# Zero-filled contraction rows and a new order of steps in a two-layer vision kernel

### What is the reference?

```python
pooled = x.reshape(Bb, Cc, n, K, n, K).sum(axis=(3, 5))          # 16x16 patches
h = einsum('bcij,ce->bije', pooled, channel_weights)             # then cls token in front
h = h + causal_attention(layernorm(h), w_attn, b_attn, w_proj, b_proj)
z = layernorm(h)
probs = softmax(z @ Wg.T + bg); top_w, top_idx = top_k(probs, 2)
hw = (einsum('td,erd->ter', z, A) + ba) * combine[:, :, None]
delta = (einsum('ter,eor->to', hw, Bm) + combine @ bb) * SCALING
qkv = z @ Wqkv.T + bqkv + delta
h = h + attention(qkv) @ Wproj.T + bproj                          # no mask here
```

### What was edited?

Matmuls that contracted fewer rows than their row group or the array has now contract all of them, the added rows holding zeros on at least one side. Scores 1 go from 14 and 17 rows to 32 in each of four row groups; keys 1 from 14 to 32; raw and shifted scores 2 from 96 and 104 to 128; the second half of the values from 69 to 128; `gram` from 13 to 128, the h0 part of projection 1 from 14 to 128; the router's second half from 65 to 128; the bias part of queries, keys and values 2 from 104 to 128. The zeros are written once: by VectorE (`gram_w`, `stack_pads` over both stacks, `tails`), GpSimd (`p1` of attention 1) and ScalarE (`rb`, `h0_w`). No output column is added or taken away. All numbers of `PLAN` and most of `SLOTS` are new, so every engine's order differs.

```diff
-pe.matmul(place(step, i)[0:k1 - k0, SL * x:SL * x + T], key(i, h, KR)[:, k0:k1], query(i, h, KR)[:, queries:T],
+pe.matmul(place(step, i)[0:k1 - k0, SL * x:SL * x + T], key(i, h, 128)[:, k0:k1], query(i, h, 128)[:, queries:T],
...
-    pe.matmul(banks_of[:, j, pitch * x:pitch * x + nk], ptn[i % 2][RG * j:RG * j + NQ, q0:q1],
-              keys[i % 2][RG * j:RG * j + NQ, t, 0:nk], start=(x == 0), stop=False)
+    pe.matmul(banks_of[:, j, pitch * x:pitch * x + nk], ptn[i % 2][RG * j:RG * j + RG, q0:q1],
+              keys[i % 2][RG * j:RG * j + RG, t, 0:nk], start=(x == 0), stop=False)
...
-    rows = slice(RG * j, RG * j + NQ + HT)
+    rows = slice(RG * j, RG * j + RG)
...
-    va[n][0:T1, 1, n * (4 * t + j), :], p1[n][0:T1, 4 * t + j, :], start=False, stop=True)
+    va[n][:, 1, n * (4 * t + j), :], p1[n][:, 4 * t + j, :], start=False, stop=True)
...
-    w_scores[r:r + NQ, t, :], ptn[i % 2][r:r + NQ, 0:T],
+    w_scores[r:r + RG, t, :], ptn[i % 2][r:r + RG, 0:T],
...
-    gram_w[:], pt[i % PT_DEPTH][0:C + 1, 0:T], start=True, stop=True)
+    gram_w[:], pt[i % PT_DEPTH][:, 0:T], start=True, stop=True)
...
-    pt[i % PT_DEPTH][0:NQ, tok], h0_w[0:NQ, :], start=True, stop=False)
+    pt[i % PT_DEPTH][:, tok], h0_w[:, :], start=True, stop=False)
...
-    xtb[i % 2][0:65, tok], rb[0:65], start=False, stop=True)
+    xtb[i % 2][:, tok], rb[:], start=False, stop=True)
...
+elif step == "stack_pads":
+    for tile in stack:
+        ins = dve.memset(tile[GR:128].rearrange("p j m t -> p (j m t)"), 0.0)
+    ins.then_inc(dve_done, 1)
+elif step == "tails":
+    dve.wait_ge(pe_done, at(0, "turn_q", "turn_k", "turn_v", "turn_b"))
+    dve.memset(p1[1][64:128].rearrange("p h q -> p (h q)"), 0.0).then_inc(dve_done, 1)
```

An example of the new order, in the start numbers of the eight images:

```diff
-    "v2": (13844, 15169, 18261, 20531, 23019, 26110, 29566, 30826),
+    "v2": (9370, 15375, 18417, 23147, 25869, 27922, 30034, 31556),
...
-    "store": (16536, 19028, 21920, 24534, 27342, 31617, 32347, 32992),
+    "store": (17145, 20185, 24261, 26460, 28710, 31159, 32714, 34052),
```

More of the change, by code:

```diff
@@ L43 @@
         "max2_4", "max2_5", "max_high2", "max_low2", "den2", "newton_a2", "newton_b2", "heads2", "result",
-        "centre", "cen_turned",
+        "centre", "cen_turned", "stack_pads", "tails",
     ),
@@ L64 @@
 PLAN = {
[12 rows of a table removed]
[L77 to L84, removed]
@@ L85 @@
-    "spread": (2723, 4824, 6792, 8051, 10218, 11696, 14765, 17041),
-    "scaled": (2821, 4922, 6892, 8127, 10397, 11834, 15093, 17110),
[27 rows of a table removed]
[L114 to L139, removed]
[52 rows of a table removed]
-    "result": (16452, 18963, 21855, 24469, 27277, 31552, 32282, 32927),
-    "store": (16536, 19028, 21920, 24534, 27342, 31617, 32347, 32992),
[12 rows of a table added]
@@ new lines @@
+    "pooled": (1862, 4084, 5894, 6525, 7937, 8704, 10119, 10622),
+    "pooled_rows": (2024, 4367, 6074, 6687, 8099, 8866, 10281, 10784),
+    "gram": (2088, 4645, 6664, 7462, 8202, 8908, 10331, 11913),
+    "prod": (2193, 4768, 6991, 7602, 8307, 9084, 10559, 12060),
+    "var": (2237, 4950, 7188, 7754, 8397, 10019, 11799, 13576),
+    "variance": (2345, 5057, 7256, 7822, 8646, 10100, 12097, 13756),
+    "deviation1": (2370, 5284, 7490, 7891, 8909, 10456, 12122, 13781),
+    "deviation_cols": (2452, 5402, 7639, 8016, 9065, 10763, 12971, 16189),
@@ new lines @@
+    "spread": (2602, 5428, 7897, 8162, 10539, 12899, 16004, 20124),
+    "scaled": (2700, 5526, 7960, 8344, 10782, 13088, 16208, 20541),
[27 rows of a table added]
+    "hidden": (7211, 9929, 13339, 15320, 19492, 20601, 24625, 26986),
+    "stats": (7274, 10036, 13397, 15566, 19755, 20659, 24905, 27045),
+    "moments": (7345, 10290, 13468, 15728, 19898, 20895, 25111, 27129),
+    "token_var": (7379, 10324, 13502, 15775, 20004, 20929, 25145, 27200),
+    "deviation2": (7415, 10381, 13527, 15800, 20029, 20954, 25170, 27225),
@@ new lines @@
+    "normal": (7533, 10490, 13774, 15909, 20178, 21052, 25252, 27425),
+    "xt": (7609, 10579, 13858, 16196, 20538, 23468, 26090, 28156),
+    "xt_high": (7675, 10645, 13948, 16314, 20691, 23554, 26198, 28273),
+    "xt_low": (7714, 10684, 13987, 16275, 20652, 23593, 26159, 28234),
+    "route": (7799, 10761, 14533, 16993, 20790, 23723, 26339, 28319),
+    "routed": (7920, 10882, 14694, 17114, 20982, 23850, 26530, 28440),
+    "rmax": (7997, 10933, 14790, 17165, 21033, 24015, 26618, 28491),
+    "rsub": (8035, 10959, 14981, 17221, 21121, 24041, 26644, 28517),
@@ new lines @@
+    "rexp": (8061, 11156, 15052, 17247, 21278, 24146, 26742, 28543),
+    "rsum": (8092, 11187, 15143, 17278, 21309, 24177, 26773, 28574),
+    "rinv": (8118, 11213, 15169, 17304, 21335, 24352, 26799, 28600),
+    "rprob": (8144, 11239, 15195, 17330, 21361, 24469, 26825, 28626),
+    "rtop": (8170, 11265, 15221, 17356, 21387, 24495, 26851, 28703),
+    "ridx": (8381, 11298, 15254, 17389, 21420, 24528, 26884, 28736),
+    "ridxf": (8427, 11344, 15300, 17435, 21466, 24574, 26930, 28782),
+    "rpick": (8453, 11535, 15398, 17461, 21492, 24600, 26956, 28808),
@@ new lines @@
+    "rcomb": (8626, 11631, 15755, 17557, 21588, 24885, 27109, 28904),
+    "weighted": (8664, 11658, 15978, 17584, 21615, 24969, 27156, 28931),
+    "hwt": (8843, 11718, 16044, 17738, 21773, 25191, 27241, 28989),
+    "hwt_rows": (8911, 11786, 16112, 17831, 21841, 25284, 27309, 29066),
+    "weight_rows": (8951, 11826, 16152, 17871, 21881, 25324, 27349, 29106),
[52 rows of a table added]
+    "result": (16948, 20120, 24196, 26395, 28645, 31094, 32649, 33987),
+    "store": (17145, 20185, 24261, 26460, 28710, 31159, 32714, 34052),
@@ L199 @@
     "load_wa": (167,),
[L200 to L203, removed]
+    "weights_a": (629,),
+    "weights_b": (943,),
+    "weights_c": (372,),
+    "weights_d": (510,),
     "centre": (1135,),
+    "stack_pads": (0,),
+    "tails": (4505,),
     "cen_turn": (1229,),
     "cen_turned": (1273,),
-    "cen_gram": (1305,),
-    "gram_rows": (1349,),
-    "fold": (1326,),
-    "folded": (1728,),
-    "side_turn": (1802,),
-    "sides": (1930,),
-    "fold_scores": (2075,),
-    "fold_values": (2798,),
-    "scores_fold": (2195,),
-    "values_fold": (3016,),
-    "turn_q": (2993,),
-    "turned_q": (3151,),
-    "turn_k": (3254,),
-    "turned_k": (3348,),
-    "turn_v": (2588,),
-    "turned_v": (2746,),
-    "turn_b": (1975,),
-    "turned_b": (2098,),
-    "spaced_b": (1818,),
-    "spaced_p": (3611,),
-    "turn_p": (3670,),
-    "turned_p": (3797,),
-    "turn_r": (3128,),
-    "turned_r": (3231,),
+    "cen_gram": (1678,),
+    "gram_rows": (1768,),
+    "fold": (1305,),
+    "folded": (1701,),
+    "side_turn": (1775,),
+    "sides": (1848,),
+    "fold_scores": (2001,),
+    "fold_values": (2677,),
+    "scores_fold": (2111,),
+    "values_fold": (2892,),
+    "turn_q": (3431,),
+    "turned_q": (3529,),
+    "turn_k": (3506,),
+    "turned_k": (3609,),
+    "turn_v": (4408,),
+    "turned_v": (4505,),
+    "turn_b": (2322,),
+    "turned_b": (2532,),
+    "spaced_b": (2174,),
+    "spaced_p": (2307,),
+    "turn_p": (2509,),
+    "turned_p": (2629,),
+    "turn_r": (3341,),
+    "turned_r": (3454,),
 }
@@ L237 @@
 SLOTS = {
-    "pooled": (10, 17, 12, 17, 10, 15, 11, 11),
-    "gram": (17, 10, 17, 17, 17, 17, 12, 11),
-    "var": (17, 10, 17, 10, 17, 17, 11, 11),
-    "spread": (10, 10, 14, 17, 11, 10, 11, 17),
[4 rows of a table removed]
-    "route": (10, 17, 10, 17, 10, 17, 17, 12),
-    "hwt": (16, 17, 12, 10, 17, 13, 17, 17),
[17 rows of a table removed]
+    "pooled": (17, 10, 14, 17, 17, 17, 14, 10),
+    "gram": (17, 17, 14, 10, 12, 17, 10, 11),
+    "var": (17, 17, 17, 10, 17, 17, 10, 11),
+    "spread": (17, 17, 10, 17, 17, 10, 17, 14),
[4 rows of a table added]
+    "route": (11, 15, 17, 17, 15, 17, 11, 17),
+    "hwt": (16, 11, 12, 17, 17, 17, 14, 12),
[17 rows of a table added]
     "cen_turn": (17,),
@@ L267 @@
     "fold": (20,),
-    "turn_q": (10,),
-    "turn_k": (10,),
-    "turn_v": (17,),
-    "turn_b": (21,),
-    "turn_p": (25,),
-    "turn_r": (17,),
[8 rows of a table removed]
-    "side_turn": (17,),
+    "turn_q": (17,),
+    "turn_k": (15,),
+    "turn_v": (11,),
+    "turn_b": (20,),
+    "turn_p": (22,),
+    "turn_r": (10,),
[8 rows of a table added]
+    "side_turn": (10,),
     "fold_scores": (10,),
-    "fold_values": (21,),
+    "fold_values": (20,),
 }
@@ L428, in build @@
         cen_t = sb("cen_t", [128, 2, NQ])
-        gram_w = sb("gram_w", [C + 1, C + 1])
+        gram_w = sb("gram_w", [128, C + 1])
         w1 = sb("w1", [NQ, 3 * HT, HG, RG])
@@ L515, in build @@
         mask_made = sem("mask_made")
-        clears = [(t[:], 0.0) for t in (w1, k_side, qv_side, va[0], max_cols, mx, mxp)]
+        clears = [(t[:], 0.0) for t in (w1, gram_w, k_side, qv_side, va[0], max_cols, mx, mxp)]
         clears += [(t[:, T:TP], 0.0) for t in (*pt, *ptn, prod)] + [(rstd_tok[:], 1.0)]
@@ L697, in _ @@
                 if step == "masks":
+                    make(pool.memset(p1[0][64:128], 0.0))
```

(26 more changed lines are left out.)

### What did one profiled run look like?

The page is one execution under the profiler, slowest core; times in us unless marked ns, Lnnn a source line. Parts: engine busy times, 40 slices in busy tenths (PEclk is TensorE's granted clock), DMA queues, the critical chain, the costliest instruction groups (busy, mean ns, idle before and its releaser), DMA issues.

```text
span 385.5 us, 7765 instructions; the slowest of 8 cores (366.4 to 385.5 us)
## 1 busy us (share of the span) xinstructions
PE 339.1 (88%) x3022; PEld 258.5 (67%) x3022; DVE 227.0 (59%) x471; ACT 172.7 (45%) x288; POOL 82.7 (21%) x119
## 2 busy tenths in 40 slices
PE   0689889899999999999999899799899988597864
PEld 0267566667677677877778778578678777476753
DVE  6424564575554366466668745896577669166522
ACT  2835122112120334333744754836765862727740
POOL 7312365365363321211010210002000201100000
PEclk9999999999999996799999999999999999958985
DMA  7999655639221120077000735001600242660001
GB/s 202 208 196 245 179 159 161 168 103 232 74 85 30 55 85 1 19 132 138 0 3 6 145 74 95 2 3 44 117 2 17 63 81 64 123 117 0 2 16 31
DMA packets 18167, 33.49 MB, mean 87 GB/s; under 512 B 2751, under 2 KB 15252, under 8 KB 18132
## 3 DMA queue, kind: packets, MB, share of 16 engines
q1 hardware_dynamic: 18132, 33.01, 37.1%
HBM read 28.15 MB, written 4.84 MB: 86 GB/s over the span
## 4 chain that ended last, share of the span: by engine, by line
PE 74%; ACT 10%; DVE 5%; DMA 4%; issue 3%; POOL 1%; SPq 1%; DVEq 0%; POOLq 0%; ACTq 0%
PE banks L1165 7%; PE banks L1090 6%; PE banks L829 6%; PE banks L865 6%; PE banks L844 5%; PE banks L1009 4%; PE banks L833 4%; PE banks L1050 4%; PE banks L1041 4%; PE banks L868 3%; PE banks L849 3%; DMA xs<-in_x_dram 3%; PE banks L817 3%; PE banks L1088 3%; PE banks L923 2%
## 5 line engine op out<-in xcount | busy, mean ns | idle before, releaser
L1419 DVE TENSOR_REDUCE part<-xs 112x14 f32<-112x896 f32 (+1 forms) x24 | 31.3, 1309 | 12.3 <-DMA xs<-in_x_dram 9.5
L865 PE MATMUL banks<-p,va 128*32 128x197 f32 x384 | 29.3, 388 | 3.5 <-DVE den L1644 1.6
L1177 ACT ACTIVATE taken<-banks 128x591 f32<-128x591 f32 x16 | 10.6, 663 | 42.1 <-PE banks L868 40.7
L829 PE MATMUL banks<-keys,ptn 14*69 14x197 f32 (+1 forms) x384 | 27.2, 406 | 1.9 <-ACT stack L1177 1.5
L817 PE MATMUL banks<-stack 96*69 96x197 bf16 (+1 forms) x192 | 24.6, 265 | 3.9 <-DMA stack<-kept 1.0
L804 PE MATMUL banks<-stack 104*69 104x197 bf16 (+1 forms) x192 | 22.4, 250 | 6.4 <-ACT stack L1177 2.5
L1090 PE MATMUL banks<-w_values,o_t 128*128 128x192 f32 x96 | 25.7, 417 | 0.0
L767 POOL TENSOR_TENSOR rstd<-rstd,minus_half 128x2 f32<-128x2 f32 x8 | 5.6, 706 | 91.7 <-DVE rstd L1573 91.7
L844 PE MATMUL banks<-ptm,keys 17*69 17x69 f32 (+1 forms) x384 | 23.2, 361 | 2.1 <-ACT p L1292 1.7
L804 PEld LDWEIGHTS banks<-stack 104*69 104x69 bf16 (+1 forms) x192 | 16.3, 106 | 10.7 <-ACT stack L1177 3.3
L817 PEld LDWEIGHTS banks<-stack 96*69 96x69 bf16 (+1 forms) x192 | 17.4, 112 | 8.9 <-ACT p L1344 1.7
(11 more groups left out here) (225 smaller groups left out, 774.0 us busy)
## 6 DMA issues: line engine op xcount, KB each, us to landing
xs<-in_x_dram SPq DMA_DIRECT2D x24, 784.0 KB, 7.8
stack<-kept SPq DMA_DIRECT2D x64, 73.9 KB, 4.0
kept<-pieces SPq DMA_DIRECT2D x24, 147.8 KB, 3.2
stack<-kept SPq DMA_DIRECT2D x16, 147.8 KB, 4.1
out_dram<-y SPq DMA_DIRECT2D x8, 96.0 KB
p<-in_L_ffn_Wqkv_dram SPq DMA_DIRECT2D x1, 432.0 KB
out_dram<-y SPq DMA_DIRECT2D x8, 51.8 KB
p<-in_L_attn_w_attn_dram SPq DMA_DIRECT2D x1, 288.0 KB
```

The source lines that it names most:

```text
L829: pe.matmul(banks_of[:, j, pitch * x:pitch * x + nk], ptn[i % 2][RG * j:RG * j + NQ, q0:q1], keys[i % 2][RG * j:RG * j + NQ, t, 0:nk], sta ...
L865: pe.matmul(place(step, i)[32 * j:32 * j + 32, SL * t:SL * t + T], va[n][:, 0, n * (4 * t + j), :], p0[n][:, 4 * t + j, :], start=True, st ...
L1177: act.activation(dst, src, ACT.Copy, scale=scale).then_inc(act_done, 1)
L1419: return dve.tensor_reduce(part[i % 2][:, t, :], x_buffer(i, t)[:, 0:rows * IMG].rearrange("p (r j w) -> p j r w", r=rows, w=P), AX.XY, AL ...
```

### What were the times without the change?

| What | Value |
|---|---|
| time, median of 3 runs | 387.98 us (386.43 to 391.21) |
| the profiled execution's own time | 387.24 us |
| its span, slowest core (core 5) | 385.5 us |
| spans of the eight cores | 366.4 to 385.5 us |
| PE busy | 339.1 us (88%) |
| PEld busy | 258.5 us (67%) |
| DVE, ACT, POOL busy | 227.0, 172.7, 82.7 us |
| share of PE in the chain that ended last | 74% |
| HBM read, written | 28.15 MB, 4.84 MB |

### What was predicted before the run?

TensorE was taken to bound the kernel, busy 88% of the span; from 387.98 us, a faster clock gives back 40 us at most, less 10 us for input and waits, leaving about 357 us, range 334 to 384.

### Faster or slower?

The edit saved 6.5% of the run time.

The changed kernel takes 363.04 us (median of 4, 360.85 to 363.94) against 387.21 us for the kernel before in the same comparison (386.13 to 391.21). The ratio is 0.935 with a 95% interval of 0.927 to 0.943: 24 us less (the two medians by themselves give 0.938). All ratios leave out executions in which one die ran slower or the time lay over 1.5% above the fastest of the same kernel; medians and ranges contain them.

The account below looks back on a forecast made before the run.

Parts of the forecast that it names:

- The sum as written: Whole kernel: from 387.98 us, 40 us at most given back by faster matmuls, less 10 us for waits, about 357 us.
- filled rows raise TensorE's clock: TensorE in attention 1: rows at work count for the clock grant, so filling rows should raise it within the first images.
- The share of time with a matmul under way: TensorE before the clock rise: as good as always busy, so busy time alone was taken not to decide the grant.
- Within the first images: Start of the run: filled rows should raise the clock here, not at about 158 us (core 5) or near 130 (core 3).
- that term: TensorE before 158 us: some 110 us can run at 343/537 = 0.64 of their time, giving back 40 us at most.
- Filled rows cost no matmul time: TensorE matmuls: filled rows cost nothing in themselves, since columns set the duration and none is added.
- columns set the duration: TensorE matmuls: duration follows the number of columns, so filled rows add nothing.
- The zeros were said to hide behind the first input: Zeros on VectorE, GpSimd and ScalarE: estimated 5 to 8 us, mostly while the first input is on its way.
- The guess of 5 to 8 us: Estimated time of the writes of zeros on VectorE, GpSimd and ScalarE.
- The 10 us taken off for waits: Input at 160 to 200 GB/s until 100 us, and faster matmuls meeting VectorE and ScalarE waits, reduce the gain by 10 us.
- The new order was counted as nothing: Order of all engines: the new order was counted as nothing, with some us either way.

### Why the forecast of 357 us came out near, and what it had wrong

The forecast was 357 us and the kernel took 363.04, 24.2 us less than before where 31 were forecast. (The sum as written, 387.98 - 40 + 10, gives 358.)

**The main cause was forecast rightly: filled rows raise TensorE's clock.** The argument was that TensorE ran slowly for the first 130 to 158 us (537 ns for `w_values` from 50 to 150 us, 343 from 250 to 300) although it was nearly always busy, and that attention 1's few contraction rows were the reason. Two runs show it. With the new order kept and all rows put back, the kernel took 404.3 us and its `w_values` matmul 554 ns between 60 and 130 us; with the rows filled in the old order it took 364.9 us; with both it takes 363.0 us and that matmul 326 ns. The rows are worth about 41 us under the new order (404.3 - 363.0), and in the old order the kernel with filled rows and their zeros took 364.9 us where the kernel before took 389.7 in the same comparison, 25 us less.

The share of time with a matmul under way did not decide it: from 50 to 100 us core 5 of the kernel before had TensorE busy 47.67 of 50 us, with `w_values` at 554 ns, and core 2 had the same busy time at a granted clock of 0.50. From 250 to 300 us core 5 was busy 47.94 of 50 us, and there `w_values` took 343 ns. Core 5, core 2 and core 5 again:

```profile
50.00:100.00 50.00, 47.67 (x336) 32.85 (x338) 28.66 (x36) 11.31 (x16) 30.45 (x24) 1.00 0.60 162
50.00:100.00 50.00, 47.67 (x344) 32.51 (x340) 28.93 (x35) 11.31 (x16) 29.89 (x24) 0.50 0.59 160
...
250.00:300.00 50.00, 47.94 (x592) 38.84 (x590) 35.54 (x81) 29.66 (x45) 2.01 (x2) 1.00 0.17 35
```

Filling the rows lifted the clock in the runs; the rule behind it was not measured.

**Which rows: the scores of attention 1 most of all.** The forecast named the matmuls of 14 and 17 rows. Filling only their scores gave 368.7 us; filling also the keys, `gram` and the h0 part (13 and 14 rows) gave 362.2 us, as much as the full change. With these filled but not the scores, and nothing else filled, five executions took 374.9 to 386.2 us. Rows filled from 65, 69 or 104 to 128 added nothing measurable. The forecast did not part these groups.

**"Within the first images" was too early; the size of that term nearly held.** The forecast let some 110 of 158 us run at 343/537 of their time and took at most 40 us for it; TensorE's busy time fell by 37.3 us between the two slowest cores. (The 537 ns is a mean with some faster matmuls in it; the pure half-clock value is 554, which gives 42 us.) But the clock did not come early and stay. On the slowest core after the change, the pooling matmul with `chan_sel` takes its half-clock 561 ns until 60 us, the 128x32 value matmul still takes 535 ns between 60 and 130 us, and the clock stays up only from about 113 us on (from 130 to 160 us the same matmul takes 334 ns); on a faster core it takes 402 ns in the mean and the core ends 9 us sooner. This step failed in its timing: the clock comes in stretches, at different times on different cores, and the slowest core sets the time. Why one core gets it sooner than another with the same program stays open.

**Filled rows cost no matmul time: right.** At full clock from 250 to 300 us, scores of 17 and of 32 rows take 360 ns each, values of 69 and of 128 rows 330, the shifted scores of 104 and 128 rows 248 to 251. That columns set the duration held in part. On core 3 after the change the value matmul of 128 rows takes 333 ns with 197 columns and 223 with 69 from 250 to 300 us (535 and 322 from 60 to 130 us), but with the same 197 columns the bf16 scores take 249 to 251 ns and the f32 matmuls 330 to 360. For the scores of attention 1, before and after:

```profile
L844 PE MATMUL banks<-ptm,keys 17*128 17x197 f32 x48 | 3.1, 360 | 0.0
L848 PE MATMUL banks<-ptm,keys 32*128 32x197 f32 x24 | 1.6, 360 | 0.0
```

**The zeros were said to hide behind the first input: wrong.** The guess of 5 to 8 us was near in size, 8.0 us for the two stack writes on VectorE alone, but they stand at the head of its order, and TensorE's first matmul comes at 22.2 us, not 12.2. What that costs in the end is open: with the writes at another place, the kernel took 360.8 us, ratio 0.933 against 0.935, since there they stood in a single wait of 10.2 us, which was 2.5 us with the zeros at the start. A place where they hold nobody was not tried.

**The 10 us taken off for waits came out near in size, but not for the reason given.** TensorE's busy time fell by 37.3 us and the span by 23.8; the 13.5 us between are idle time of TensorE. The forecast named the input and waits on VectorE and ScalarE that faster matmuls would meet. In the trace 10.0 of the 13.5 us are the later start, 22.2 us against 12.2, made by the zeros that were to cost nothing. That the two errors covered each other is luck.

**The new order was counted as nothing: right where rows are filled, not without.** With filled rows, old and new order take 364.9 and 363.0 us, with intervals that overlap widely. With old rows the new order and the zeros together take 404.3 us against 389.7 before, 4% slower. By the traces of the slowest cores, 404.4 against 385.5 us, TensorE is busy 346.9 us against 339.1 and idle 57.5 against 46.4, and 10.0 of these 11.1 us are the later start. The 7.8 us of longer matmuls go with a clock that is still low late in the run: 0.50 to 0.75 in each 10 us from 150 to 200 us, where the kernel before has 0.92 in the mean. What of that the order does was not separated from the zeros.

### What carries over to other kernels?

Where TensorE looks nearly always busy, compare the duration of one matmul shape early and late in the trace; here it was 1.6 times as long early (554 ns against 343), with the granted clock of core 2 at 0.50 there. Matmuls that contract few rows of a row group can then be filled with zero rows; here that took no extra matmul time (360 ns for the scores with 17 rows and with 32) and lifted the clock (`w_values` 326 ns from 60 to 130 us, where it had taken 554). Fill the smallest contractions first, since here those from 13 to 17 rows carried everything that could be measured. Count the writes of zeros as instructions of their engine, and look in the chain of waits at what stands behind them, because here 8 us of them kept TensorE waiting 10.0 us longer at the start, and 7.7 us longer where they were moved to.

### What did the runs show of the hardware that was not expected?

A filled contraction was faster than a short one beside full ones, 333 ns against 373. The projection of attention 1 mixes one matmul of h0 with three of `w_values` in each half. From 250 to 300 us at full clock, before: 

```profile
L1090 PE MATMUL banks<-w_values,o_t 128*128 128x192 f32 x18 | 3.7, 343 | 0.0
L1088 PE MATMUL banks<-h_w,pt 14*128 14x192 f32 x6 | 1.8, 373 | 0.0
```

and after:

```profile
L1094 PE MATMUL banks<-w_values,o_t 128*128 128x192 f32 x24 | 4.6, 326 | 0.0
L1092 PE MATMUL banks<-h_w,pt 128*128 128x192 f32 x8 | 2.0, 333 | 0.0
```

The filled h0 part is 40 ns shorter and its unchanged neighbours 17 ns. In the new order with the scores filled but the h0 part at 14 rows they were back at 343 and 373 ns. Why a 14-row contraction between 128-row ones takes longer was not shown. Over the whole trace the two lines are busy 18.2 + 8.2 = 26.4 us after and, with the h0 part at 14 rows, 19.9 + 9.4 = 29.3 us: 2.9 us for eight images, a small part of the gain.

The granted clock in the records is no safe witness by itself. Core 5 of the kernel before has 1.00 from 50 to 140 us while its matmuls take half-clock durations, 554 ns for `w_values` from 60 to 130 us where it later takes 343; core 2 shows 0.50 from 50 to 100 us, has the same 561 and 554 ns for its matmuls there from 60 to 100 us, and ends no later (381.6 against 385.5 us).
